# A two-layer attention and feed-forward kernel: where the first feed-forward products and the fourth output projection stand in TensorE's order

## The edit

Three things are changed, all on TensorE's list, in each of the four sequences. The fourth output projection of layer 0's attention is put in front of the transposes of x1's tiles 0 and 1, which now stand together behind the projections. The four `keep_clock` matmuls ahead of the feed-forward block are taken out. The gate and up products of m = 0 and m = 1 are made in two halves of 256 tokens: as soon as the low parts of tiles 0 and 1 are there, the first halves of gate m=0 and m=1 are made, then the transposes of tile 2, the first half of up m=0, the transposes of tile 3, the first half of up m=1; behind the wait for all four low parts come the four second halves, and then m = 2 to 7 as before.

```diff
                         product(ps[:, bank, 0:C], t, wo_s[l], 0, C, (None, bout_r)[l]).then_inc(proj[l].sem, 1)
-                        if l == 0 and t >= 2:
-                            split_tr(b, "x1", x_all[:, b * NT:(b + 1) * NT, :], normed[0].at(b, t - 1), t - 2)
+                    if l == 0:
+                        for t in (0, 1):
+                            split_tr(b, "x1", x_all[:, b * NT:(b + 1) * NT, :], normed[0].at(b, t + 1), t)
...
-                for t in (NT - 2, NT - 1):
-                    split_tr(b, "x1", x_all[:, b * NT:(b + 1) * NT, :], normed[0].at(b, t + 1), t)
+                def up_half(w, bank, m, half):
+
+                    q0 = half * T // 2
+                    for part in (0, 1):
+                        for k in range(KC):
+                            ins = pe.matmul(ps[:, bank, q0:q0 + T // 2], w[:, k, m * P:(m + 1) * P], xT[:, part, k, q0:q0 + T // 2],
+                                            start=(part + k == 0), stop=(part == 1 and k == KC - 1))
+                    return ins
+
                 pe.wait_ge(w_int8.sem, 48)
-                keep_clock(0, IDLE_FFN)
+                pe.wait_ge(*lo["x1"].at(b, 2))
+                up_half(wg_sb, 0, 0, 0)
+                up_half(wg_sb, 1, 1, 0)
+                split_tr(b, "x1", x_all[:, b * NT:(b + 1) * NT, :], normed[0].at(b, NT - 1), NT - 2)
+                up_half(wu_sb, 2, 0, 0)
+                split_tr(b, "x1", x_all[:, b * NT:(b + 1) * NT, :], normed[0].at(b, NT), NT - 1)
+                up_half(wu_sb, 3, 1, 0)
                 pe.wait_ge(*lo["x1"].at(b, NT))
-                for m in range(NI):
+                for m in (0, 1):
+                    up_half(wg_sb, m, m, 1).then_inc(gated.sem, 1)
+                    up_half(wu_sb, 2 + m, m, 1).then_inc(upped.sem, 1)
+                for m in range(2, NI):
                     for w, bank0, sig, free in ((wg_sb, 0, gated, silued), (wu_sb, 2, upped, fused)):
-                        if m >= 2:
-                            pe.wait_ge(*free.at(b, m - 1))
+                        pe.wait_ge(*free.at(b, m - 1))
```

More of the change, by code:

```diff
@@ L76 @@
 PROB_BUFS = 3
-IDLE_HEAD, IDLE_STACK, IDLE_TAIL, IDLE_FFN = 6, 6, 4, 4
+IDLE_HEAD, IDLE_STACK, IDLE_TAIL = 6, 6, 4
 IDLE_LOAD, IDLE_IN_HEAD, IDLE_IN_STACK = 8, 2, 4
```

## The program it belongs to

```python
x = L0_attn_x
x = _layernorm(x + _L0_attn_ref(x, ...))   # windowed attention, 16 query and 4 key heads
x = _layernorm(x + _L0_ffn_ref(x, ...))    # the block of this case
x = _layernorm(x + _L1_attn_ref(x, ...))   # causal attention, 16 heads
x = _layernorm(x + _L1_ffn_ref(x, ...))    # 16 experts, top 2, and a shared one
```

```python
gate = silu((x @ w_gate) * s_gate)
up = (x @ w_up) * s_up
return ((gate * up) @ w_down) * s_down
```

## The kernel as it stood

| | |
|---|---|
| median of 3 runs | 995.63 us (992.62 to 998.64) |
| the profiled execution | 998.8 us, span 997.0 us |
| mean granted TensorE clock in the profile | 0.897 of full speed |
| TensorE matmul busy | 827.6 us (83%), 5521 instructions |
| TensorE weight load busy | 641.7 us (64%) |
| VectorE busy | 555.6 us (56%) |
| ScalarE busy | 492.1 us (49%) |
| GpSimd busy | 348.5 us (35%) |

### One profiled run, no edit

How to read it: one execution, slowest core, us unless ns; L and a number is a source line. 1 busy time by engine, 2 the same in 40 slices (tenths; PEclk the granted TensorE clock), 3 DMA queues, 4 the chain that set the end, 5 groups by cost and what they waited for, 6 DMA issues and landing times. The chain is left out here.

```text
span 997.0 us, 15493 instructions
## 1 busy us (share of the span) xinstructions
PE 827.6 (83%) x5521; PEld 641.7 (64%) x5534; DVE 555.6 (56%) x1381; ACT 492.1 (49%) x1064; POOL 348.5 (35%) x630
## 2 busy tenths in 40 slices
PE   6996999889789997988899889699984328999946
PEld 3775766577577566756756677477643318889935
DVE  5543478465337845814685473347825406688924
ACT  3373555745455475554447645355462106555503
POOL 6762502415341032344303326251141560045521
PEclk9697999979799997988999798799996658999978
DMA  8049000000000000000000000003323220045452
GB/s 225 2 26 247 1 1 2 2 1 24 1 1 1 2 2 1 3 23 0 1 2 2 1 2 2 1 1 136 127 52 80 74 99 20 17 139 155 139 201 84
DMA packets 34626, 47.27 MB, mean 47 GB/s; under 512 B 9948, under 2 KB 27998, under 8 KB 33688
## 3 DMA queue, kind: packets, MB, share of 16 engines
q1 hardware_dynamic: 25184, 20.29, 8.5%
q0 software_dynamic: 6656, 23.27, 7.3%
q10 hardware_dynamic: 2712, 2.73, 0.8%
HBM read 20.09 MB, written 18.69 MB: 39 GB/s over the span
## 5 line engine op out<-in xcount | busy, mean ns | idle before, releaser
L1033 DVE TENSOR_REDUCE negmax<-ps 128x2 fp32r<-128x512 f32 (+4 forms) x304 | 176.9, 628 | 45.0 <-PE ps L1347 42.5
L765 ACT ACTIVATE prob<-ps 128x448 f32<-128x448 f32 (+2 forms) x320 | 151.1, 524 | 57.5 <-PE ps L1360 55.0
L1347 PE MATMUL ps<-kT,qT 128*128 128x256 f32 (+4 forms) x512 | 150.8, 371 | 0.0
L1360 PE MATMUL ps<-qT,kT 128*128 128x192 f32 (+4 forms) x512 | 122.6, 328 | 10.2 <-ACT prob L765 4.7
L572 POOL TENSOR_TENSOR carry_p<-neg_half 128x1 f32<-128x1 f32 x80 | 16.4, 205 | 284.0 <-ACT prob L765 284.0
L1360 PEld LDWEIGHTS ps<-qT,kT 128*128 128x128 f32 x512 | 82.9, 198 | 47.3 <-ACT prob L765 32.5
L577 POOL TENSOR_SCALAR_AFFINE_SELECT prob<-prob 128x512 f32<-128x512 f32 (+1 forms) x192 | 110.1, 602 | 0.0
L1347 PEld LDWEIGHTS ps<-kT,qT 128*128 128x128 f32 x512 | 95.6, 200 | 3.0 <-issue 0.8
L1374 PE MATMUL ps<-prob,v_aug 128*32 128x256 f32 (+4 forms) x1024 | 77.7, 411 | 13.3 <-POOL prob L577 13.1
L902 DVE TENSOR_TENSOR xT<-ps,xT 128x256 fp32r<-128x256 f32 x96 | 39.4, 420 | 78.0 <-ACT xT L653 75.8
L616 POOL DMA_INDIRECT token_y<-ys_sb,y_row x47 | 45.1, 959 | 89.6 <-DVE ys_sb L1194 89.0
(11 more groups left out here) (206 smaller groups left out, 1835.8 us busy)
## 6 DMA issues: line engine op xcount, KB each, us to landing
xs_sb<-slot_x SPq DMA_DIRECT2D x47, 129.0 KB
slot_x<-zeros SPq DMA_DIRECT2D x1, 6016.0 KB, 33.2
w_sb<-in_w POOLq DMA_DIRECT2D x4, 1408.0 KB, 12.3
w_sb<-in_w POOLq DMA_DIRECT2D x5, 704.0 KB, 9.1
x_all<-in_x SPq DMA_DIRECT2D x4, 512.0 KB, 3.8
w_sb<-token_y SPq DMA_DIRECT2D x2, 1024.0 KB, 11.7
w_sb<-token_y ACTq DMA_DIRECT2D x2, 1024.0 KB, 12.6
out<-y_all SPq DMA_DIRECT2D x4, 512.0 KB, 2.9
```

Source lines behind the costliest of these rows:

```text
L765: act.activation(prob[:, part % PROB_BUFS, j, 0:n], ps[:, 3 + i % 3, 0:n], ACT.Exp, scale=SCALE).then_inc(exped[l].sem, 1)
L1033: dve.tensor_reduce(out=negmax[:, t, s * GH + j * mh:s * GH + (j + 1) * mh], in_=ps[:, k % 3, 0:mh * n].rearrange("p (h n) -> p h n", n=n) ...
L1347: ins = pe.matmul(dst[:, jj, :], qT[:, h // 2, t * P:(t + 1) * P], kT[:, k_block(h), k0:k0 + n], start=False, stop=True, skip_group_check= ...
L1360: ins = pe.matmul(ps[:, 3 + item % 3, col:col + n], kT[:, k_block(h), kt * P:(kt + 1) * P], qT[:, h // 2, q0:q0 + n], start=True, stop=Tru ...
```

## Forecast, written ahead of the run

TensorE's longest waits were for transposes of normalised tiles, 25.0 us in 21 waits. Case A's 2.9 plus 3 x 2.24 gave 9.6 us, so 995.63 - 9.6 = 986.0; own range 984.0 to 989.3, with run spread 982 to 993.

## Measured

Run time went down by 1.3%.

The changed kernel takes 986.88 us (median of 21 runs, 973.41 to 998.33), the kernel before 995.51 us beside it (21 runs, 989.41 to 1003.14). The ratio of the comparison is 0.9866, 95% interval 0.9835 to 0.9897. It leaves out runs more than 1.5% above the fastest of their kernel, which are 9 of the changed kernel's 21, the profiled one among them, and none of the kernel before's; the two medians alone give 0.9913, 8.6 us less. The profiled execution took 988.6 us, span 986.8.

A forecast was written before the change was run, and what follows sets the result against it.

The forecast's parts named there:

- The projection: Fourth output projection moved ahead of x1's transposes: 0.95 us moves into a 1.01 us wait, gain 0, ends -0.3 and 0.
- The halves' price: Half products of gate and up, m=0 and m=1: 0.122 us per 128x256 matmul, ends 0.117 and 0.276.
- Tile 3 hardly later: Tile 3's transposes, queued behind first halves: at 91.70 instead of 91.64, 0.06 us later, set against 0.27 from removed filler.
- Case A: Halves at 2.4 GHz: m=0 and m=1 leave 1.95 us instead of 4.86, gaining 2.9 us a batch.
- The mixture for the other three: Batches 1 to 3, clock level at the halves uncertain: middle of Case A and Case B, 2.24 us each.
- Case B: First halves at 1.2 GHz, second at 2.4: tile 3 1.34 us late, gain 1.57 us a batch.
- Filler out: Four 512-column matmuls a batch ahead of the feed-forward block, in waiting time: removal gains 0, beyond 0.27 us set off elsewhere.
- Rival 1: Second halves, filler gone: also at 1.2 GHz, gain 0.11 us a batch, 995.2, middle 992; chance 0.17.
- Rivals 2 and 3: Feed-forward block: another engine paces it, 995.6, chance 0.07; or 1.2 GHz lasts into m=2, 1004.2, chance 0.05.
- The signs named beforehand: Changed profile, batch 0: tile 3 near 91.7, m=2 about 95.2, VectorE's tile 3 addition at 88.55, clock 1.00.
- The rule on transposes: Ahead of the halves: transposes not counting as activity, level falls, Case B everywhere, 989.3; a fifth of the forecast's chance.

The follow-up runs named there:

- the second profile: The changed kernel run again unedited, beside two variants and against the kernel before: ratio 0.9908 (0.9875 to 0.9941).

## Afterwards

### Why the prediction was right

*The projection: 0.* Shown by the run with it alone.

*The halves' price: 0.122 a matmul.* Batch 0's four second halves take 95.47 - 93.54 = 1.93 us, worked out as 1.95.

*Tile 3 hardly later.* 3.85 us after tile 1 instead of 3.67: 0.18 late, not 0.06. The first half started 0.15 us behind the low part of tile 1 (89.97 + 0.39 = 90.36, VectorE), where I had put 0.07, and the first halves, with transposes between them, took 1.03 and 0.56 to the next start instead of 0.98 and 0.49.

*Case A, 2.9.* 3.07 in batch 0, the batch for which the clock row had been read. The sum comes out term by term: 4.86 - 1.93 = 2.93 for the products, less 0.18 for tile 3, and 0.32 more because the second halves start 1.31 us after tile 3's transposes (93.54 - 92.23) and not 1.63, most of it the filler being gone. Of the 3.07, 1.28 is the clock's share by the run with filler among the transposes; the prediction had 1.1.

*The mixture for the other three, 2.24 each.* They came out at 1.98, all three alike, and at 1.95 to 2.00 in the second profile. Case B in its form, the level falling ahead of the halves, is seen in the run with the projection back and in one batch with the filler back, not here: here it fell within the first halves, so the gate halves were fast and the up halves slow. That the middle of A and B lay near is luck: it stood for some batches of either kind, and these three were of neither. The sum is 9.0 instead of 9.6 in the profile.

*Filler out, 0.* This term was put at nothing because the filler stands in waiting time, and as an edit that is wrong: by itself the removal costs 4.9 us in the stages, and the whole kernel 1% more. In the change it does not show because the halves stand where the filler stood, and with them the level was back at 2.4 GHz before m=2 in every batch. Rival 1 had the mechanism, and with the halves in place it did not decide. The stages with the filler put back behind the halves are 0.2 us longer at the high level and 0.7 or more at the low one; the time of that kernel shows no cost.

*Rivals 2 and 3.* ScalarE, VectorE and GpSimd followed the earlier start: from m=2 to the first down projection it is 11.19 us before and after. No product of m=2 ran at the low level. The signs named beforehand came, 0.3 to 0.5 us later than written since the stage began 0.4 later: tile 3 at 92.23, m=2 at 95.47, VectorE's addition for tile 3 at 88.96 straight after tile 0's low part.

*The rule on transposes.* The forecast that was drawn from it, B in all batches, did not come. Batch 0 kept the level, though TensorE made only transposes between 87.06 and 90.51, and the others lost it only after the gate halves had begun. Filler between the transposes kept the level in every batch of the four kernels that had it. The Trainium skill ("TensorE: Matmul & The Clock Gate", Part 4, PE-mode transpose) says that transposes do not count as TensorE activity in the way other matmuls do. What the filler did fits that, but it would fit as well if transposes counted and there were too few of them; no run here has a stretch of dense transposes alone, so the rule is not shown.

That the measured median, 986.88, lies within 1 us of the 986.0 is partly luck: in the profiles the stages gave 0.6 less than forecast and the rest of the program 1.2 more, by the medians the gain is 8.6 and not 9.6, and single executions of the changed kernel differ by 25 us.

### What to carry to other kernels

In a chain in which TensorE waits for a normalisation, work that needs only the first tiles can gain twice: by what is done ahead (1.8 us a batch here), and by keeping the clock up for what follows (1.28, in one batch of four here, in all four with filler in the waits). Before pricing filler at nothing, read the granted clock on both sides of it, and take it out alone. Where equal batches or equal executions differ by microseconds, compare their granted clocks before looking for a cause in the program, and do not read a few microseconds of whole time as the worth of an edit.

### What the runs showed of the hardware

Four filler matmuls were worth 1.0 to 1.4 us a batch although they ran at 1.2 GHz themselves. The low level at the ends of the attentions cost up to 7 us a batch: the same work took 163.05 us at a mean clock of 0.92 and 156.09 at 1.00, the latter with 32 more matmuls on TensorE by its edits.
